# New orders in the token stage of a vision tower, and 23 unread products in four early waits of TensorE

## The chip, the cores and the metric

The kernel runs on the 8 cores of one Trainium2 chip. Each core computes 8 of the 64 images by itself; no data passes between cores. The time is the device time of the slowest core in microseconds, the median of several executions. The profile is one execution, recorded on all cores; the page of the profile is that of the slowest core, core 0.

## The reference

The reference is a tower of two layers on 64 images of 224 x 224, cut into 196 patches. What matters here is the token stage, the first half:

```
h = patches @ W.T                                      # 196 tokens, 192 wide
x = layernorm(h)
q, k, v = x @ qkv.T ; eta = sigmoid(x @ lr) / 16       # 12 heads of 16
Z1 = k @ W1 + b1                                       # one gradient step per image
g  = eta/196 * ln_fused_l2_bwd(Z1, v - k, gamma, beta) # a normalisation per head
W1n, b1n = W1 - k.T @ g, b1 - sum(g)
h += (q + layernorm_per_head(q @ W1n + b1n)) @ proj.T + bias
y = layernorm(h)
e = argmax(y @ router)                                 # one of 4 experts per token
h += gelu(y @ w1[e] + b1[e]) @ w2[e] + b2[e] + y
```

After it come softmax attention with rotary positions (L1 attention) and a soft mixture of 64 experts with 16 slots each, whose weights are streamed from memory. The change leaves both as they are.

## The kernel before

The token stage runs image by image, as a pipeline of three stages over 8 steps and a tail. In step s, image f = s is in its front (patch embedding, layernorm, the projections z, k and the learning rate), image m = s - 1 in its middle (gradient step, new W1, zbar, output projection), and image n = s - 2 in its mixture of experts. A token tile is 98 partitions times two halves, so most operations come in pairs.

Every engine has its own program, in which the order of the work is written out by hand: a function `body(f, m, n)` for GpSimd (L378), TensorE (L637), ScalarE (L798) and VectorE (L1026) calls the pieces in turn. The engines meet only at semaphores: a piece waits for a count and its last instruction raises one. An engine takes its instructions strictly in the order of its program, so a piece that waits holds everything behind it. Steps 0 and 1 have no n, and step 0 has no m either.

The pieces that the prediction speaks of, in the order of the data:

- `embed` (L440), `layernorm` and `root` give rstd on GpSimd (a power, L348); `normalise` (L82) makes xn on VectorE, `turn_x` transposes it on TensorE (L91), `xnT_out` copies it out on ScalarE.
- `project_z` in two halves and `project_kl` (L456); `z_squares` on ScalarE (L749), `z_variance` on VectorE (L880), `z_root` on GpSimd gives grstd (L348), `x_hat` on VectorE (L907).
- For image m: `gamma2_xh` on GpSimd, `less_target`, `coefficient`, `grad_in` on VectorE, `gradient` on TensorE (L489), `new_w1` on VectorE, `zbar` on TensorE (L499), `zbar_squares` on ScalarE (L774), `zbar_variance` on VectorE (L880), `zbar_root` on GpSimd gives zrstd (L348), `normalise_zbar` on VectorE makes zb, `turn_zb` (L91) and `project_out` (L521) on TensorE, `add_residual` on VectorE. `project_kl` of image f waits for `add_residual` of image m, as both use the bank KL.
- `project_q` (L479) opens the step of TensorE that follows.
- For image n: `hidden`, `router`, then `read_logits` and `choose` on VectorE (L990, nine small operations, a wait between each), `turn_chosen` on TensorE, `chosenT_out` on ScalarE, `bias`, `whole_outputs` and `shared_outputs` on TensorE, `add_bias` and `add_expert` on VectorE. `residuals` (L981) adds the normalised tokens to h; it and the operations of `choose` count one semaphore, `moe_steps`, up to 12 an image, and `turn_chosen` waits for its 11th.

Some preparation of the attention is worked into the early steps: `prepare_squares` (ScalarE, four squares of the slot matrix phi, L1421), after the step `SQUARES_STEP`; `prepare` with piece 0 (VectorE, scaled weights), piece 1 (sums of the squares, L1406), pieces 2 and 3 (phi times its roots, L1414), in the steps of `PIECES`; `prepare_roots` (GpSimd, L1428) after steps 2 and 3. `prepare_squares` waits for all five weight loads of the attention, which SyncE issues behind those of the token stage.

Before step 0 TensorE embeds image 0, waits for the identity, turns xn, multiplies weights once (`prepare`, L413) and waits for `weights_ready`, which VectorE raises after its own preparation.

The 8 banks of PSUM are Z[0], Z[1], KL, QX, GB, HB[0], HB[1] and YB.

## Time and profile before

| what | value |
|---|---|
| median of 3 runs | 745.21 us (744.99 to 798.01) |
| the profiled execution, its own time | 744.23 us |
| its span, first to last instruction of core 0 | 742.0 us |
| spans of the 8 cores | 731.1 to 742.0 us |
| mean granted clock of TensorE, core 0 | 0.951 |
| TensorE busy | 675.3 us (91%) |
| VectorE, ScalarE, GpSimd busy | 62%, 42%, 23% |

In the rows below PE is TensorE's products, PEld its loads of weights, DVE VectorE, ACT ScalarE, POOL GpSimd. A row of the timeline has the start, the duration, the engine, the line of the kernel, the operation, output and inputs, shapes and count; in brackets stands how long the engine had been idle before it and what ended that. A granted clock of 1.00 is TensorE's level of 2.4 GHz, 0.50 its level of 1.2 GHz.

### The profile page before, as it was taken

What the parts mean: (1) busy time and instruction counts of PE and PEld (TensorE: products, weight loads), DVE (VectorE), ACT (ScalarE), POOL (GpSimd) and SP (SyncE); (2) the same over time, 40 slices, a digit from 0 to 9 for tenths busy, and PEclk for the clock granted to TensorE, in tenths of its full rate; (3) what the DMA queues carried; (4) which work ended last, traced back from release to release, by engine and by line L of the source; (5) the groups of instructions that cost most, each with busy time, mean ns of one, the idle gap of its engine ahead of it and who ended that gap; (6) DMA issues with size and microseconds to landing.
All of it is one profiled execution on the core that took longest, in us unless ns stands there. A gap on an engine that the chain in (4) does not pass through costs nothing.

```text
span 742.0 us, 13612 instructions; the slowest of 8 cores (731.1 to 742.0 us)
## 1 busy us (share of the span) xinstructions
PE 675.3 (91%) x5160; PEld 576.9 (78%) x5160; DVE 457.0 (62%) x1419; ACT 312.3 (42%) x878; POOL 174.2 (23%) x174
## 2 busy tenths in 40 slices
PE   4579899999998999999999999897799989999995
PEld 3357677877777677788888888776689989999995
DVE  4336677876686548889888888866633333333326
ACT  1114143443433446575665756673343313223211
POOL 2352655465522001111111111101200111101112
PEclk9858799999999979999999999998889999999998
DMA  8100000000000090010101101011768999999422
GB/s 230 46 1 12 0 12 12 12 1 1 1 1 1 12 288 31 3 43 1 45 2 43 43 3 43 2 44 46 210 170 214 257 311 289 317 275 288 98 62 65
DMA packets 44888, 65.59 MB, mean 88 GB/s; under 512 B 2640, under 2 KB 35190, under 8 KB 44503
## 3 DMA queue, kind: packets, MB, share of 16 engines
q1 hardware_dynamic: 35240, 58.28, 27.3%
q10 hardware_dynamic: 9584, 6.45, 4.3%
q8 instruction: 41, 0.67, 0.4%
q14 instruction: 23, 0.19, 0.1%
HBM read 50.93 MB, written 7.50 MB: 79 GB/s over the span
## 4 chain that ended last, share of the span: by engine, by line
PE 66%; DVE 16%; ACT 5%; DMA 5%; POOL 5%; issue 2%; ACTq 0%; POOLq 0%; DVEq 0%; SPq 0%
PE psum L2392 7%; PE psum L2401 6%; PE psum L2361 5%; PE psum L1667 5%; PE psum L1713 4%; PE psum L1523 4%; POOL tm_zrstd L348 4%; DMA expw_x<-slots 3%; PE psum L456 3%; PE psum L2367 3%; ACT ad_weights L1813 3%; PE psum L1580 2%; PE psum L1593 2%; PE psum L91 2%; PE psum L552 2%
## 5 line engine op out<-in xcount | busy, mean ns | idle before, releaser
L2470 ACT ACTIVATE exp_hid<-psum,expw_vectors 128x128 f32<-128x128 f32 x192 | 51.3, 398 | 111.1 <-PE psum L2367 111.1
L1813 ACT ACTIVATE ad_weights<-psum,ad_npk 98x98 f32<-98x98 f32 x192 | 56.1, 397 | 30.4 <-DVE ad_npk L1959 30.4
L1469 POOL TENSOR_TENSOR ad_s_rstd<-ad_s_veps,ad_mhalf 128x2 f32<-128x2 f32 x32 | 22.6, 706 | 178.9 <-DVE ad_s_veps L2053 178.9
L2325 POOL TENSOR_TENSOR exp_y_tile<-exp_y_tile,exp_b 128x768 f32<-128x768 f32 x14 | 23.2, 1677 | 153.8 <-DMA exp_y_tile<-exp_y 153.8
L2510 DVE COPY exp_y<-psum 128x384 f32<-128x384 f32 x32 | 17.8, 557 | 60.6 <-PE psum L2392 60.6
L1667 PE MATMUL psum<-ad_d_xnT,ad_phi 96*128 96x196 f32 x256 | 52.6, 353 | 0.6 <-ACT ad_d_xnT L1840 0.6
L1713 PE MATMUL psum<-ad_d_xn,ad_d_weights 98*128 98x193 f32 x256 | 48.6, 332 | 1.6 <-ACT ad_slot_in L1860 1.6
L2401 PE MATMUL psum<-exp_y_tile,mix_weights 128*98 128x193 f32 x256 | 46.3, 330 | 0.7 <-DVE exp_acc L2527 0.7
L1667 PEld LDWEIGHTS psum<-ad_d_xnT,ad_phi 96*128 96x128 f32 x256 | 44.8, 202 | 2.1 <-ACT ad_d_xnT L1840 0.8
L456 PE MATMUL psum<-tm_w_in,tm_xnT 96*98 96x384 f32 (+3 forms) x128 | 43.2, 481 | 3.3 <-DVEq L1089 2.1
L2392 PE MATMUL psum<-expw_w,exp_hid 128*128 128x192 f32 x264 | 46.1, 328 | 0.0
L348 POOL TENSOR_TENSOR tm_zrstd<-tm_zvar,tm_mhalf 98x24 f32<-98x24 f32 x8 | 34.7, 4342 | 47.6 <-DVE tm_zvar L882 47.6
L1713 PEld LDWEIGHTS psum<-ad_d_xn,ad_d_weights 98*128 98x128 f32 x256 | 41.5, 190 | 5.6 <-issue 4.4
L2392 PEld LDWEIGHTS psum<-expw_w,exp_hid 128*128 128x128 f32 x264 | 43.2, 190 | 0.5
L2401 PEld LDWEIGHTS psum<-exp_y_tile,mix_weights 128*98 128x98 f32 x256 | 41.0, 165 | 2.3 <-issue 1.0
L1860 ACT ACTIVATE ad_slot_in<-psum,ad_s_shift,ad_s_rstd 128x192 f32<-128x192 f32 x64 | 29.7, 525 | 19.8 <-POOL ad_s_shift L1483 19.8
L1956 DVE TENSOR_REDUCE ad_peak<-psum 98x9 f32<-98x882 f32 x32 | 34.3, 1073 | 5.7 <-PE psum L1584 5.7
L348 POOL TENSOR_TENSOR tm_grstd<-tm_gvar,tm_mhalf 98x24 f32<-98x24 f32 x8 | 33.5, 4193 | 16.8 <-DVE tm_gvar L882 16.8
L1593 PE MATMUL psum<-ident,ad_weights 98*98 98x98 f32 x288 | 34.4, 253 | 2.6 <-ACT ad_weights L1813 0.9
L1523 PE MATMUL psum<-ad_w_in,ad_xnT 96*98 96x192 f32 (+3 forms) x128 | 36.7, 422 | 0.0
L2361 PE MATMUL psum<-exp_xT_a,expw_w 128*128 128x128 f32 x288 | 35.9, 283 | 0.7 <-ACT exp_hid L2470 0.7
L2361 PEld LDWEIGHTS psum<-exp_xT_a,expw_w 128*128 128x128 f32 x288 | 34.8, 199 | 1.1 <-issue 1.0
(261 smaller groups left out, 1506.8 us busy)
## 6 DMA issues: line engine op xcount, KB each, us to landing
expw_w<-in_soft_w SPq DMA_DIRECT2D x23, 1152.0 KB, 15.4
exp_w<-in_soft_w SPq DMA_DIRECT2D x9, 1152.0 KB, 13.4
expw_x<-slots SPq DMA_DIRECT2D x16, 384.0 KB, 13.0
exp_y_tile<-exp_y ACTq DMA_DIRECT2D x64, 96.0 KB, 8.2
slots<-ad_slot_in SPq DMA_DIRECT2D x7, 768.0 KB, 3.2
tm_xp<-in_patches SPq DMA_DIRECT2D x8, 196.0 KB, 2.4
tm_moe<-in_moe SPq DMA_DIRECT2D x1, 1259.0 KB, 12.3
out<-exp_acc SPq DMA_DIRECT2D x8, 147.0 KB
```

The lines of the kernel that those rows point to most:

```text
L348: nc.gpsimd.tensor_tensor(out[:], x[:], mhalf[:, 0:x.shape[1]], ALU.pow).then_inc(done, 1)
L456: mm = nc.tensor.matmul(o, xnT[f.b][0:K, c, t * TP:(t + 1) * TP], w_in[0:K, c, lo:hi], start=c == 0, stop=c == 1)
L1523: mm = nc.tensor.matmul(o, xnT[0:K, c, t * TP:(t + 1) * TP], w_in[0:K, c, lo:hi], start=c == 0, stop=c == 1)
L1593: mm = nc.tensor.transpose(ps[0:TP, j, columns], weights[:, j, columns], ident[0:TP, 0:TP])
L1667: mm = nc.tensor.matmul(ps[0:128, cols_bank(n, q), s * TOKENS:(s + 1) * TOKENS], phi[:, c, (2 * q + s) * 128:(2 * q + s + 1) * 128], d_xnT ...
L1713: mm = nc.tensor.matmul(ps[0:128, sums_bank(n, q), s * (D + 1):(s + 1) * (D + 1)], d_weights[q % 2][:, t, s * 128:(s + 1) * 128], d_xn[n % ...
L1813: ins = nc.scalar.activation(weights[:, j, columns], ps[0:TP, j, columns], ACT.Exp, bias=npk[:, h, t:t + 1])
L1956: nc.vector.tensor_reduce(peak[:, group, 2:2 + CAUSAL // TP], ps[0:TP, 0:GH, 0:CAUSAL].rearrange("p h (b k) -> p h b k", k=TP), AX_X, ALU. ...
L2361: nc.tensor.matmul(out_at(m, e), w_1[k % W1_BUFS][:, e, m * 128:(m + 1) * 128], xT_a[k % 2][:, e], start=m == 0, stop=False, skip_group_ch ...
L2392: mm = nc.tensor.matmul(ps[0:ROWS, bank, parity * D:(parity + 1) * D], hid[k % 2][:, m, e], w_2[k % W2_BUFS][:, e, m], start=m == 0, stop= ...
L2401: mm = nc.tensor.matmul(ps[0:TP, bank, t * (D + 1):(t + 1) * (D + 1)], mix_weights[:, n, tile, tokens], y_tile[tile % Y_BUFS][:, n], start ...
L2470: ins = nc.scalar.activation(hid[k % 2][:, m, e], ps[0:128, HIDS[e], m * ROWS:(m + 1) * ROWS], ACT.Gelu, bias=b_1[:, k * GE + e, m:m + 1])
```

## The change

It moves pieces within the four programs and adds products to TensorE's.

- TensorE: a new function `occupy(bank, count)` issues products of the embedding's weights with themselves, 98 x 192 from 128 rows, into a bank that is free there; nobody reads them. Eight follow the first `embed`, six stand ahead of the wait for `weights_ready`, six ahead of `turn_x` in step 1, three ahead of `gradient` in step 1.
- Step 1: `turn_x` and the first half of `project_z` of image 1 stand ahead of `gradient` of image 0, and on VectorE `layernorm` and `normalise` of image 1 around `x_hat` of image 0, which opened the work of image 0 at the end of step 0 before. GpSimd's `root` and ScalarE's `xnT_out` move along.
- From step 2 on: both halves of `project_z` come ahead of `turn_chosen`; `bias` follows `whole_outputs`, which now begins with the bank HB[1] and waits for ScalarE's copy of the turned choices ahead of YB. ScalarE's `z_squares` come ahead of `chosenT_out`. On VectorE `zbar_variance` and `residuals` come ahead of `read_logits` and `choose`; `turn_chosen` waits for the 12th count.
- The squares of phi move from the end of step 1 to the end of step 0, piece 1 of `prepare` from step 2 to step 1, behind `zbar_variance`; piece 0 follows `normalise_zbar` in step 1.
- In the tail `residuals` come ahead of `choose`.

```diff
@@ -119,8 +119,8 @@
 Experts = namedtuple("Experts", "sync gpsimd tensor scalar vector")
 
 
-PIECES = {1: (0,), 2: (1,), 3: (2,), 4: (3,)}
-SQUARES_STEP = 1
+PIECES = {3: (2,), 4: (3,)}
+SQUARES_STEP = 0
 ROOT_STEPS = {2: 0, 3: 1}
 
 
@@ -142,7 +142,7 @@
     MOE_STEPS = 12
     Y_USES = EXPERTS + 1
     HIDDEN_PARTS = 4
-    CHOSEN_STEPS = 11
+    CHOSEN_STEPS = MOE_STEPS
     memory = ExitStack()
     st = Stage(nc, memory, "tm")
     sb, sem = st.sb, st.sem
@@ -378,9 +378,10 @@
         def body(f, m, n):
 
             if n is not None: m_root(n)
+            if m is not None and m.n is FIRST: root(f)
             if m is not None: gamma2_xh(m)
             if m is not None: g_xh(m)
-            if f is not None and f.n is not FIRST: root(f)
+            if m is not None and m.n is not FIRST and f is not None: root(f)
             if m is not None: zbar_root(m)
             if f is not None: z_root(f)
 
@@ -442,6 +443,11 @@
             if 1 in tiles:
                 mm.then_inc(tok_done, 1)
 
+        def occupy(bank, count):
+
+            for _ in range(count):
+                nc.tensor.matmul(bank[0:TP, 0:D], w_tok[:, 0, 0:TP], w_tok[:, 0], start=True, stop=True)
+
         def turn_x(f):
 
             pe.wait_ge(xn_done, f.n + 1)
@@ -606,7 +612,7 @@
 
         def output_places(pair):
 
-            return (YB, WHOLE[2 * pair]), (HB[1 - pair], WHOLE[2 * pair + 1])
+            return (HB[1 - pair], WHOLE[2 * pair + 1]), (YB, WHOLE[2 * pair])
 
         def whole_outputs(n, pair):
 
@@ -615,6 +621,8 @@
             else:
                 pe.wait_ge(y_used, n.n * Y_USES + 2)
             for out, b in output_places(pair):
+                if pair == 0 and out is YB:
+                    pe.wait_ge(m_xnT_done, 2 * n.n + 2)
                 for t in range(TT):
                     nc.tensor.matmul(out[0:TP, t * D:(t + 1) * D], hidT[:, b, t * TP:(t + 1) * TP], w_2[:, b],
                                      start=t == 0, stop=False, skip_group_check=True)
@@ -623,7 +631,7 @@
 
             shared = (1, 4)[pair]
             for t in range(TT):
-                for half, (out, b) in enumerate(output_places(pair)):
+                for half, (out, b) in enumerate(reversed(output_places(pair))):
                     rows = slice(half * KB, (half + 1) * KB)
                     mm = nc.tensor.matmul(out[0:TP, t * D:(t + 1) * D], hidT[rows, shared, t * TP:(t + 1) * TP], w_2[rows, shared],
                                           start=False, stop=True, skip_group_check=True)
@@ -643,17 +651,22 @@
             if n is not None and n.n == FIRST: pe.wait_ge(moe_in, 16)
             if n is not None: hidden(n)
             if n is not None: router(n)
+            if m is not None and m.n is FIRST:
+                occupy(HB[0], 6)
+                turn_x(f)
+                project_z(f, 0)
+                occupy(HB[0], 3)
             if m is not None: gradient(m)
             if m is not None: skip_out(m)
             if n is not None: last_hidden_pair(n)
             if m is not None: zbar(m)
-            if f is not None and f.n is not FIRST: turn_x(f)
+            if f is not None and f.n > 1: turn_x(f)
             if n is not None: last_hidden_blocks(n)
-            if f is not None: project_z(f, 0)
+            if f is not None and f.n != 1: project_z(f, 0)
+            if f is not None: project_z(f, 1)
             if n is not None: turn_chosen(n)
-            if f is not None: project_z(f, 1)
+            if n is not None: whole_outputs(n, 0)
             if n is not None: bias(n)
-            if n is not None: whole_outputs(n, 0)
             if m is not None: turn_zb(m)
             if n is not None: shared_outputs(0)
             if m is not None: project_out(m)
@@ -661,9 +674,11 @@
             if f is not None: project_kl(f)
 
         embed(image(FIRST))
+        occupy(HB[0], 8)
         pe.wait_ge(ident_in, 16)
         turn_x(image(FIRST))
         prepare()
+        occupy(Z[1], 6)
         pe.wait_ge(weights_ready, 1)
         att = attention.tensor(pe)
         for step in range(IMAGES):
@@ -803,12 +818,13 @@
             if n is not None and n.n == FIRST: act.wait_ge(moe_in, 16)
             if n is not None: gelu(n, 1, (0, 2))
             if n is not None: gelu(n, 2, (1, 3))
+            if m is not None and m.n is FIRST: xnT_out(f)
             if m is not None: zbar_squares(m)
-            if f is not None and f.n is not FIRST: xnT_out(f)
+            if f is not None and f.n > 1: xnT_out(f)
             if n is not None: gelu(n, 3, (4,))
             if n is not None: gelu(n, 4, (5,))
+            if f is not None: z_squares(f)
             if n is not None: chosenT_out(n)
-            if f is not None: z_squares(f)
             if m is not None: zbT_out(m)
             if f is not None: z_out(f)
             if f is not None: kl_out(f)
@@ -1028,27 +1044,33 @@
             if f is not None: early = Steps(dve, early_steps, f.n * EARLY_STEPS) if f.n is not FIRST else first_early
             if m is not None: late = Steps(dve, late_steps, m.n * LATE_STEPS)
             if n is not None: moe = moe_own[n.n]
+            if step == 1:
+                layernorm(f, early)
+                x_hat(m)
+                normalise(f)
             if n is not None: m_normalise(n)
             if m is not None: less_target(m)
             if m is not None: coefficient(m, late)
             if m is not None: grad_in(m, late)
-            if f is not None and f.n is not FIRST: layernorm(f, early)
+            if f is not None and step > 1: layernorm(f, early)
             if m is not None: new_w1(m, late)
-            if f is not None and f.n is not FIRST: normalise(f)
+            if f is not None and step > 1: normalise(f)
+            if m is not None: zbar_variance(m, late)
+            if step == 1: attention.prepare(dve, 1)
+            if n is not None: residuals(n, moe)
             if n is not None: read_logits(n)
             if n is not None: choose(n, moe)
-            if m is not None: zbar_variance(m, late)
-            if n is not None: residuals(n, moe)
             if f is not None: z_variance(f, early)
             for piece in PIECES.get(step, ()):
                 attention.prepare(dve, piece)
             if m is not None: normalise_zbar(m)
+            if step == 1: attention.prepare(dve, 0)
             if n is not None: add_bias(n, moe)
             if n is not None: add_expert(n, 0)
             if n is not None: add_expert(n, 1)
             if m is not None: add_residual(m)
             if m is not None: m_layernorm(m, moe_own[m.n])
-            if f is not None: x_hat(f)
+            if f is not None and f.n is not FIRST: x_hat(f)
             if n is not None: add_expert(n, 2)
             if n is not None: add_expert(n, 3)
             assert f is None or early.n == EARLY_STEPS
@@ -1104,8 +1126,8 @@
         att.fold_shift()
         read_logits(before)
         new_w1(last, late)
+        residuals(before, moe)
         choose(before, moe)
-        residuals(before, moe)
         att.rotate_terms(0, 1)
         zbar_variance(last, late)
         att.rotate_terms(0, 0)
@@ -1127,8 +1149,8 @@
         att.layernorm(1)
         att.normalise(1)
         read_logits(last)
+        residuals(last, moe)
         choose(last, moe)
-        residuals(last, moe)
         att.weightsT_last(0, 0)
         att.peaks(0, 1)
         add_bias(last, moe)
```

## Rows read from the trace of the kernel before

**Rows 1.** Spans and mean granted clock of the cores: core 4

```profile
core 4: 739.0 us, clock 0.947
```

**Rows 2.** Core 0 by stretches: us, busy (x count) of PE, PEld, DVE, ACT, POOL; clock, DMA

```profile
37.00:48.00 11.00, 10.43 (x33) 6.80 (x31) 2.79 (x9) 1.30 (x3) 4.86 (x2) 0.50 0.01 1
```

**Rows 3.** Timeline of core 0, first 62 us: start us, us, what, idle before

```profile
12.30 0.86 PE L91 MATMUL psum<-ident,tm_xn 98*96 98x98 f32 x4 [3.38 <-DVE tm_xn L82]
...
17.14 0.36 DVE L1082 TENSOR_TENSOR tm_w_qp<-psum,tm_ttt_weights 1x192 f32<-1x192 f32 x1 [1.73 <-PE psum L426]
...
19.21 6.99 PE L456 MATMUL psum<-tm_w_in,tm_xnT 97*98 97x384 f32 x16 [2.10 <-DVEq L1089]
...
30.15 0.63 DVE L907 TENSOR_TENSOR tm_xh<-tm_zt,tm_grstd 98x192 f32<-98x192 f32 x2 [4.34 <-POOL tm_grstd L348]
...
36.07 1.62 PE L489 MATMUL psum<-tm_g,tm_k 98*97 98x96 f32 x8 [7.24 <-DVE tm_g L934]
...
37.13 0.69 POOL L348 TENSOR_TENSOR tm_rstd<-tm_veps,tm_mhalf 98x2 f32<-98x2 f32 x1 [3.47 <-DVE tm_veps L76]
...
51.79 0.89 PE L91 MATMUL psum<-ident,tm_zb 98*96 98x98 f32 x4 [3.54 <-DVE tm_zb L958]
...
56.77 3.04 PE L456 MATMUL psum<-tm_w_in,tm_xnT 97*98 97x204 f32 x8 [0.65 <-DVE h L964]
...
60.34 1.68 ACT L1421 ACTIVATE ad_slot_in<-ad_phi 96x512 f32<-96x512 f32 x3
```

**Rows 4.** The chain that ended last, core 0: start us, us, what

```profile
19.21 5.45 PE psum L456 x8
...
76.13 3.91 DVE ad_phi_sum L1406 x4
```

**Rows 5.** Timeline of core 0, step 2 and a settled step

```profile
80.76 0.89 PE L91 MATMUL psum<-ident,tm_zb 98*96 98x98 f32 x4 [3.50 <-DVE tm_zb L958]
...
91.36 1.50 PE L479 MATMUL psum<-tm_xnT,tm_ttt_weights 97*96 97x196 f32 x8
...
144.13 0.93 PE L489 MATMUL psum<-tm_g,tm_k 98*97 98x96 f32 x8
...
147.80 0.49 ACT L774 ACTIVATE tm_zsq<-psum 98x384 f32<-98x384 f32 x1 [3.38 <-PE psum L499]
...
148.78 0.55 DVE L880 TENSOR_REDUCE tm_zvar<-tm_zsq 98x24 f32<-98x384 f32 x1
...
154.66 0.54 PE L91 MATMUL psum<-ident,tm_zb 98*96 98x98 f32 x4 [0.66 <-DVE tm_zb L958]
...
161.03 1.50 PE L479 MATMUL psum<-tm_xnT,tm_ttt_weights 97*96 97x196 f32 x8
```

**Rows 6.** Waits of TensorE on core 0, 93 to 207 us: total, times, longest

```profile
PE psum L91 <- DVE tm_zb L958: 3.3, 5, 0.7
```

**Rows 7.** The chain of core 4, first steps

```profile
18.08 4.63 PE psum L456 x8
...
51.64 3.04 PE psum L456 x8
```

**Rows 8.** Timeline of core 4, step 2, TensorE alone

```profile
74.94 0.54 PE L91 MATMUL psum<-ident,tm_zb 98*96 98x98 f32 x4 [3.50 <-DVE tm_zb L958]
...
82.98 1.50 PE L479 MATMUL psum<-tm_xnT,tm_ttt_weights 97*96 97x196 f32 x8
```

**Rows 9.** project_q (L479) on core 0, then core 4: ns min/median/max, first and last start

```profile
L479 PE MATMUL psum<-tm_xnT,tm_ttt_weights x64: 327/329/534, 26.0 to 208.6; 97*96 97x196 f32 x32, 96*96 96x196 f32 x32
...
L479 PE MATMUL psum<-tm_xnT,tm_ttt_weights x64: 327/329/534, 23.9 to 200.3; 97*96 97x196 f32 x32, 96*96 96x196 f32 x32
```

**Rows 10.** Two operations of DVE with two inputs in SBUF, core 0

```profile
L918 DVE SCALAR_TENSOR_TENSOR tm_coef<-tm_coef,tm_grstd x8: 182/656/660, 33.0 to 209.7; 98x24 f32<-98x24 f32 x8
...
L1948 DVE TENSOR_TENSOR ad_qk<-ad_rot_c,ad_att_weights x16: 548/551/559, 223.9 to 451.4; 98x384 f32<-98x384 f32 x16
```

**Rows 11.** Timeline of core 0, GpSimd in the tail of the token stage

```profile
222.30 4.16 POOL L348 TENSOR_TENSOR tm_zrstd<-tm_zvar,tm_mhalf 98x24 f32<-98x24 f32 x1 [10.80 <-DVE tm_zvar L882]
```

## The prediction

> **What bounds the kernel now.** I read the spans of the cores first: core 0 ends last, with the span of 742.0 us; core 4 ends at 739.0 [rows 1]. Then the stretches of the token stage: from 37 to 48 us TensorE is busy, but at a granted clock of 0.50, its level of 1.2 GHz [rows 2]. The timeline shows why: in the first steps TensorE waits 3.38, 2.10, 7.24 and 3.54 us [rows 3], and its products afterwards run at half rate; a wait of 3.50 us in step 2 does the same [rows 5]. The settled steps from 93 us on are nearly full: the waits list holds 3.3 us of TensorE there in five steps of 23 us, 0.7 us each [rows 6]. The granted clock of the first 25 us reads 1.00, yet the eight products of project_z take 5.45 us [rows 4], twice what they take later; there I go by the durations and call it the lower level. Last I compared cores: core 4 issues its last project_q 8.3 us before core 0 (200.3 against 208.6) [rows 9] and yet ends only 3 us before it. What follows that point takes 742.0 - 208.6 = 533.4 us on core 0 and 739.0 - 200.3 = 538.7 us on core 4. So a gain in the first steps has to be worked out for both cores, as the one that gains less may then end last.
>
> The profiled execution took 744.23 us, its span is 742.0: 2.2 us lie around it. The median of the runs is 745.21, 0.1% above it; I work from the profile.
>
> **The products that nobody reads.** There are 8 + 6 + 6 + 3 = 23, 192 columns wide. project_z's, 384 wide, took 5.45 / 8 = 0.68 us each at the lower level [rows 4]; so these cost 0.34 us there and 0.17 at the upper. The first eight (2.7 us at most) lie in the wait of 3.38 us ahead of turn_x, which DVE's xn ends; 0.7 us is left. The next six (2.0 or 1.0 us) lie in the wait of 2.10 us ahead of project_z: a cover just as long as they are at the lower level. The last nine lie in the 7.24 us ahead of gradient. They write banks that are written with a fresh start later on the same engine, so nobody waits for them. I cost them at 0; with all covers gone they would cost 23 x 0.34 = 7.8 us. What they are to give is the upper level for the products behind them.
>
> **Step 0.** project_z's eight products took 5.45 us on core 0 and 4.63 us on core 4 [rows 4, 7]; at the upper level half of 5.45, 2.7 us. That saves 2.7 and 1.9 us. If TensorE is up already at prepare, DVE's wait of 1.73 us for its products [rows 3] goes too, and weights_ready comes up to 1.7 us earlier. Ends: 0 and 1.7; cores start at different points against the clock's changes, so I take about the middle, 0.8. Step 0 gives 3.5 us on core 0, 2.7 on core 4.
>
> **Step 1, from the end of project_z to project_kl(1).** On core 0 this is 19.21 + 5.45 = 24.66 to 56.77, 32.1 us; on core 4 22.71 to 51.64, 28.9 us [rows 3, 4, 7]. In the new order:
> - squares, variance and GpSimd's root until x_hat can start: 30.15 - 24.66 = 5.5 us, as before.
> - layernorm of image 1 now stands ahead of x_hat on DVE, and its input comes from ScalarE behind the four squares of phi, which moved from step 1 to step 0 and whose wait for the last weights moves with them, ahead of q_out and h_out. Layernorm alone is 1.1 us (it began as gradient's wait ended, and the root after it started at 37.13); the squares take 2.3 us (three in 1.68 [rows 3]), and if all of that showed it would be 2.9, as the products ahead of h_out hide 0.5. I take 1.7.
> - x_hat to gradient: 36.07 - 30.15 = 5.9 us, and 0.6 us because normalise(1) now competes with GpSimd's gamma2 product: 6.5.
> - gradient, new_w1, zbar and its square at the upper level, as in a settled step, from 144.13 to 147.80 + 0.49 = 148.29 [rows 5]: 4.2 us; 0.7 for the variance: 4.9.
> - then DVE does the sums of phi (3.91 us, moved here from step 2 [rows 4], 4.2 with their last add) while GpSimd's root runs (4.16 [rows 11]); then z_variance 0.8 and normalise_zbar 0.6: 5.6 us. TensorE is idle for some five us here and falls to the lower level, as it did in the 3.54 us of before.
> - turn_zb to project_kl, at the lower level as before: 56.77 - 51.79 = 5.0 us.
>
> Sum 29.2 us: 2.9 less on core 0, 0.3 more on core 4, which had been the quicker one here. Where TensorE also falls in the gap ahead of turn_x(1), some 3 us, this grows by about 2 us; that is in the range.
>
> **Step 2.** The sums of phi are gone from DVE, where the chain led through them (76.13 us [rows 4]) to zb and turn_zb. Of the wait of 3.50 us [rows 5] about 0.3 is left, as in the settled steps below: 3.2 us saved. From turn_zb to the next project_q core 0 then needed 91.36 - 80.76 = 10.6 us, core 4 82.98 - 74.94 = 8.0, a settled step 161.03 - 154.66 = 6.4 [rows 5, 8]: without the fall 4.2 and 1.7 us. Step 2 gives 7.4 us on core 0, 4.9 on core 4. GpSimd's root of phi still stands behind z_root in its queue; step 3 carried the same one, and took no longer than the others.
>
> **Steps 3 to 7.** TensorE's one wait is for zb [rows 6]. zbar's square was ready at 148.29 but DVE took it up at 148.78, behind choose [rows 5]; now it comes first, 0.46 us sooner. In steps 3 and 4 the product with phi stands before normalise_zbar and eats half of it: 0.2 + 0.2 + 3 x 0.46 = 1.8 us. choose now ends some 2.5 us later (variance, residuals and DVE's wait for the square come before it); turn_chosen moved behind the second half of project_z and is reached 1.4 us later, when before it had 1.1 us to spare: nothing waits. The added wait of TensorE, ahead of the half that goes to YB, is for ScalarE's copy of the turned choices, which now follows z_squares; bias and turn_zb queue behind it. The four products of the other half lie between, 0.7 us; if the copy comes later than that, the 0.3 us that TensorE still waits for zb hide it. No DMA is issued by a step that moved. z_squares ahead of chosenT_out, bias behind the whole outputs and their swapped halves move the same work within the same sum: 0, with 0.2 us a step either way. The swaps in the tail stand beside waits that last longer: 0.
>
> **Sum.** Core 0: 3.5 + 2.9 + 7.4 + 1.8 = 15.6, so 726.4 us. Core 4: 2.7 - 0.3 + 4.9 + 1.8 = 9.1, so 729.9 us. The kernel's time is that of the slowest: 729.9 + 2.2 = 732 us, 1.8% under 745.21. Core 4's fate is meant as a pattern: any core may draw it.
>
> **Rivals.** *The clock stays up all through step 1.* Then turn_zb to project_kl and project_kl itself halve, some 3 us more, and the late part may be kinder to the slowest core: 727 us. For it: the nine products in the gap. Against it: nothing fills the five us behind zbar.
>
> *The products don't do what they are for*, being too few or too early. Step 0 saves nothing, step 1 costs core 4 some 4 us more (new order, old clock), and only steps 2 to 7 give, 6.7 us on core 4: 739 + 4.3 - 6.7 + 2.2 = 739 us. For it: 2.10 us of cover is short. Against: core 4's project_z was quicker than core 0's by 0.8 us without any help.
>
> *Slower: choose waits for GpSimd.* The new order puts choose, small operations of DVE with two inputs in SBUF, under GpSimd's long root. coef's operation of that kind takes 656 ns beside a GpSimd product and 182 ns at its shortest [rows 10]. If each root held DVE so, choose would end 3.5 us later, turn_chosen would stop TensorE, and turn_zb come 3 us later than before in each of six steps: 18 us against the 7.3 gained elsewhere on core 4 (9.1 less 1.8), so 739 + 10.7 + 2.2 = 752 us, up to 775 if the clock falls each time. It decides from 1.2 us a step on. Against it: ad_qk, two SBUF inputs of 98x384, first ran at 223.9, inside a root of 222.30 to 226.46, and its longest is 559 ns with a median of 551 [rows 10, 11]; so the root doesn't hold DVE. The Trainium skill ("SBUF — State Buffer", section "Who interferes with whom") says that a DVE instruction with two SBUF inputs contends with a GpSimd one that reads SBUF, and that whoever came first has the port for its whole instruction; by that rule the result is this rival's. The row of coef agrees with it, that of ad_qk doesn't, and the measurement decides.
>
> **How the numbers follow.** Forecast 732 us, chance 0.60, own range 727 to 737. Clock all up, 727 us: 0.22. Products without effect, 739 us: 0.12. Choose held, 752 us: 0.06. Range 724 to 739: it takes in the first two rivals and step 1's 2 us. About 2% is what a measurement of this kernel can tell from no change, 730.3 us on the fast side. A quarter of the forecast (0.15) and nine tenths of the first rival (0.20) lie below it: faster 0.35. Slower by over 2% (760) is half of the last rival, 0.03; the rest, 0.62, is within 2%.
>
> **What would show it.** Right: the 5.45 us of project_z fall to about 3; gradient starts around 33 to 34 us; the wait ahead of turn_zb grows to 5 us in step 1 and nearly vanishes in step 2; project_q of step 3 at 75 to 78 us on both cores instead of 83 and 91; the wait for zb in steps 3 to 7 is near 1.5 us. Wrong: project_z still above 4.5 us, DVE's choose over 0.3 us an operation, a ScalarE that waits for weights ahead of h_out, or a core whose late part takes over 539 us.

## The result, and the profile after

The changed kernel takes 728.64 us (median of 6 runs, 725.88 to 816.36); the kernel before took 745.1 on the same chip. The ratio is 0.9772, with a 95% interval of 0.9749 to 0.9795: 2.3% faster. The few runs far above the others are disturbed ones, which the ratios leave out. The profiled execution took 729.39 us; its span of 727.2 is that of core 5.

Spans and mean granted clock of four cores after [rows 1]:

```profile
core 0: 723.4 us, clock 0.962
...
core 3: 726.8 us, clock 0.963
core 4: 723.5 us, clock 0.961
core 5: 727.2 us, clock 0.965
```

Core 0 gave up 18.6 us, core 4, the pattern of the forecast, 15.5. The timeline of core 0 answers to [rows 3, 5] (L449 are the unread products, L1443 the squares of phi):

```profile
14.38 2.12 PE L449 MATMUL psum<-tm_w_tok 128*98 128x192 f32 x12
...
16.87 4.22 PE L462 MATMUL psum<-tm_w_in,tm_xnT 97*98 97x384 f32 x16 [0.38 <-DVEq L1111]
...
23.09 1.67 ACT L1443 ACTIVATE ad_slot_in<-ad_phi 96x512 f32<-96x512 f32 x3 [1.34 <-DMA ad_mhalf<-in_mhalf]
...
27.08 0.63 DVE L923 TENSOR_TENSOR tm_xh<-tm_zt,tm_grstd 98x192 f32<-98x192 f32 x2
...
29.29 0.54 PE L91 MATMUL psum<-ident,tm_xn 98*96 98x98 f32 x4 [3.61 <-DVE tm_xn L82]
...
30.40 2.88 PE L462 MATMUL psum<-tm_w_in,tm_xnT 97*98 97x384 f32 x4 [0.57 <-ACT tm_xnT L758]
...
33.07 2.13 PE L449 MATMUL psum<-tm_w_tok 128*98 128x192 f32 x6
...
34.99 1.51 PE L495 MATMUL psum<-tm_g,tm_k 98*97 98x96 f32 x8
...
45.66 0.89 PE L91 MATMUL psum<-ident,tm_zb 98*96 98x98 f32 x4 [5.31 <-DVE tm_zb L974]
...
50.65 3.04 PE L462 MATMUL psum<-tm_w_in,tm_xnT 97*98 97x204 f32 x8 [0.65 <-DVE h L980]
...
71.76 0.54 PE L91 MATMUL psum<-ident,tm_zb 98*96 98x98 f32 x4 [0.35 <-DVE tm_zb L974]
...
78.12 1.50 PE L485 MATMUL psum<-tm_xnT,tm_ttt_weights 97*96 97x196 f32 x8
```

The reader is to see four things. The wait ahead of project_z is 0.38 us, where it was 2.10. In step 1 TensorE still waits 3.61 us ahead of turn_x, and what follows, half of project_z, takes 2.88 us; the three unread products behind it take 2.13 us, and gradient starts only as they end. (A row counts two records for each product here: x12 are the six, x6 the three.) The 5.31 us ahead of turn_zb are the forecast's. In step 2 the wait is 0.35 us, where it was 3.50.

The chain of core 0, two pieces that answer to [rows 4]:

```profile
16.87 2.84 PE psum L462 x8
...
40.38 3.90 DVE ad_phi_sum L1428 x4
```

project_z halved, and the sums of phi stand in the chain of step 1 now, not in that of step 2. The stretches of core 0 (us, busy and count of PE, PEld, DVE, ACT, POOL, then granted clock, DMA share, GB/s) answer to [rows 2]:

```profile
30.50:36.00 5.50, 5.50 (x17) 3.91 (x18) 2.53 (x5) 0.00 (x0) 0.28 (x1) 0.50 0.00 0
37.00:43.00 6.00, 3.16 (x18) 1.89 (x16) 4.35 (x8) 1.04 (x3) 2.54 (x1) 1.00 0.00 0
44.00:57.00 13.00, 10.12 (x31) 8.24 (x32) 9.70 (x33) 1.86 (x6) 7.64 (x6) 0.50 0.00 0
60.00:210.00 150.00, 147.26 (x969) 118.12 (x967) 112.37 (x376) 61.22 (x143) 82.05 (x46) 1.00 0.02 6
```

TensorE fell twice, behind the wait for turn_x and behind the wait for zb, and then not again in the token stage. The fall of before in step 2 is gone; there core 0 had this stretch:

```profile
80.00:89.00 9.00, 8.24 (x32) 6.49 (x34) 4.73 (x18) 2.52 (x4) 5.46 (x4) 0.50 0.00 0
```

On core 3 the first wait was 2.69 us and it didn't fall there.

TensorE's waits on core 0 from 78 to 192 us, five settled steps [rows 6]:

```profile
PE psum L91 <- DVE tm_zb L974: 2.0, 5, 0.5
```

project_q on cores 0, 4, 5 and 3: ns min/median/max, first and last start [rows 9]:

```profile
L485 PE MATMUL psum<-tm_xnT,tm_ttt_weights x64: 327/329/534, 20.9 to 193.5; 97*96 97x196 f32 x32, 96*96 96x196 f32 x32
...
L485 PE MATMUL psum<-tm_xnT,tm_ttt_weights x64: 327/329/534, 20.4 to 192.6; 97*96 97x196 f32 x32, 96*96 96x196 f32 x32
...
L485 PE MATMUL psum<-tm_xnT,tm_ttt_weights x64: 327/329/534, 21.1 to 193.9; 97*96 97x196 f32 x32, 96*96 96x196 f32 x32
...
L485 PE MATMUL psum<-tm_xnT,tm_ttt_weights x64: 327/329/534, 20.9 to 189.0; 97*96 97x196 f32 x32, 96*96 96x196 f32 x32
```

The last project_q of core 0 came 15.1 us sooner, that of core 4 7.7. What follows it took 723.4 - 193.5 = 529.9, 530.9, 533.3 and, on core 3, 537.8 us. Core 3 was 4.9 us ahead of core 5 here and ended 0.4 us before it. Below, the tail starts with the first of the eight products of that project_q, 1.2 us earlier, and late parts are counted from there.

An operation of choose on core 0 (ns min/median/max, first and last start):

```profile
L1016 DVE TENSOR_TENSOR tm_chosen<-tm_chosen,tm_left x24: 161/162/164, 67.8 to 226.7; 98x2 f32<-98x2 f32 x24
```

GpSimd's root of that step runs from 66.71 for 4.41 us; the first of these operations lies in it and takes no longer than the last.

### The profile page after: what moved, and what is told of

The parts are those of the page before. It is cut to its first block, busy times and chain, and to the rows that moved or that the text cites. A ratio compares the mean times of both kernels' runs of the same rounds, so it can differ in the third digit from the quotient of the medians.

```text
span 727.2 us, 13704 instructions; the slowest of 8 cores (717.5 to 727.2 us)
## 1 busy us (share of the span) xinstructions
PE 673.0 (93%) x5206; PEld 579.2 (80%) x5206; DVE 458.2 (63%) x1419; ACT 312.7 (43%) x878; POOL 174.2 (24%) x174
## 4 chain that ended last, share of the span: by engine, by line
PE 68%; DVE 14%; ACT 6%; DMA 5%; POOL 4%; issue 3%; SPq 0%; POOLq 0%; ACTq 0%; DVEq 0%
PE psum L2414 8%; PE psum L2423 6%; PE psum L2383 5%; PE psum L1689 5%; PE psum L1735 4%; PE psum L1545 4%; DMA expw_x<-slots 3%; PE psum L462 3%; POOL tm_zrstd L348 3%; PE psum L2389 3%; ACT ad_weights L1835 3%; PE psum L1602 2%; PE psum L1615 2%; PE psum L558 2%; PE psum L91 2%
## 5 line engine op out<-in xcount | busy, mean ns | idle before, releaser
L462 PE MATMUL psum<-tm_w_in,tm_xnT 96*98 96x384 f32 (+3 forms) x128 | 38.3, 445 | 1.6 <-DVE h L980 0.6
## 6 DMA issues: line engine op xcount, KB each, us to landing
exp_w<-in_soft_w SPq DMA_DIRECT2D x9, 1152.0 KB, 13.7
```

The source lines that it names most:

```text
L462: mm = nc.tensor.matmul(o, xnT[f.b][0:K, c, t * TP:(t + 1) * TP], w_in[0:K, c, lo:hi], start=c == 0, stop=c == 1)
```

## The experiments

Theory A, by the prediction's steps: the products buy step 0 (TensorE at the upper level for project_z), the orders buy the stall of step 2 and some of each settled step, and what stays is TensorE's idle time in step 1 with the falls behind it. The kernel before ran beside each group on the same chip.

**The orders without the products.** The four calls of `occupy` are taken out.

```diff
-        occupy(HB[0], 8)
-        occupy(Z[1], 6)
-                occupy(HB[0], 6)
-                occupy(HB[0], 3)
```

> The changed kernel without its 23 unread products; all new orders stay. Theory A (the products give TensorE its upper level in step 0, as predicted): the eight products of project_z take 4.6 to 5.5 us again instead of 2.8, weights_ready comes about 1.5 us later, and the time is 3 to 4 us above the changed kernel's 728.6: about 732. Theory B (the orders carry all of the gain, the clock rises by itself soon enough): 728 to 729, with project_z slower but that loss hidden behind the wait for the loads of the attention's weights.

733.08 us, 0.983 of before (0.9797 to 0.9863). Ahead of project_z the 2.10 us are back, and project_q of step 1 starts at 24.1 to 26.3 us instead of 20.0 to 21.2. Of these 4 us about 2 are left at the start of the tail (193.4 us on average of the cores, 191.5 with the products). Two differences go with the rest: ScalarE's squares of phi don't wait for their weights here, where they waited 0.4 to 2.1 us in the changed kernel, and gradient starts 0.3 us behind its input, where it took 1.9 to 2.2 us on seven cores with three products ahead of it. The time is the one of theory A, and the orders are most of the gain.

**The products without the orders.** The kernel before with eight, six and, ahead of the gradient, nine products.

```diff
         embed(image(FIRST))
+        occupy(HB[0], 8)
...
         prepare()
+        occupy(Z[1], 6)
...
+            if m is not None and m.n is FIRST: occupy(HB[0], 9)
             if m is not None: gradient(m)
```

> The kernel before with 8 + 6 products in the same first two waits and 9 in its wait of 7.2 us ahead of gradient; no order is changed. Theory A: step 0 gains 3.5 us on every core, step 1 some 2 us where gradient and new_w1 then run at the upper level, step 2 keeps its wait of 3.5 us and the fall after it: 739 to 741. Theory B (the products do little by themselves): 744 to 745, as the slowest core is one whose clock rose early anyway.

742.45 us, 0.9956 (0.9931 to 0.9982). In the timeline of core 0 project_z has its 0.38 us, and step 2 its old wait:

```profile
17.22 4.22 PE L461 MATMUL psum<-tm_w_in,tm_xnT 97*98 97x384 f32 x16 [0.38 <-DVEq L1097]
...
76.22 0.89 PE L91 MATMUL psum<-ident,tm_zb 98*96 98x98 f32 x4 [3.50 <-DVE tm_zb L966]
```

The time lies between the two theories. So 0.4% for the products, 1.7% for the orders, 2.3% together.

**Without the three products ahead of gradient.**

```diff
                 project_z(f, 0)
-                occupy(HB[0], 3)
             if m is not None: gradient(m)
```

> The changed kernel without the three products ahead of gradient in step 1. Theory A (on the seven cores of eight whose clock fell in the wait ahead of turn_x these three stand on the path at the lower level, 0.36 us each, as gradient's data had been ready 1.9 us before): gradient starts 1.0 us sooner there, time 727.5 to 728. Theory B (they bring the clock's rise forward, so that what follows them would be later without them): gradient starts sooner, but zbar and its square come 1 to 2 us later than in the changed kernel, time 729 to 731.

732.67 us, 0.9834 (0.9784 to 0.9885): not told apart from the changed kernel, whose interval it overlaps. Gradient starts at most 0.3 us behind its complete input, where it took 1.9 to 2.2 us on seven cores, so the three did stand in its way. But the tail starts at 189.8 to 192.3 us, hardly sooner: on core 0 the granted clock then stays at 0.50 through zbar, and turn_zb comes at 45.67 us as with them. Three cores drew late parts of 538 us and more. Between the two theories this run doesn't decide.

**The sums of phi back in step 2.**

```diff
-PIECES = {3: (2,), 4: (3,)}
-SQUARES_STEP = 0
+PIECES = {2: (1,), 3: (2,), 4: (3,)}
+SQUARES_STEP = 1
...
-            if step == 1: attention.prepare(dve, 1)
```

> The changed kernel with the squares and the sums of phi back in steps 1 and 2, where they were before. Theory A (as predicted: their sums on VectorE hold zb in step 2, and TensorE falls to its lower level after that wait): the wait ahead of turn_zb in step 2 is 3.3 to 3.8 us again instead of 0.4, project_q of step 3 comes 4 to 7 us later, less 0.5 to 1.5 us that step 1 gains; time 732 to 735. Theory B (the new orders alone would have hidden the sums, as zbar's variance comes first): wait under 1.5 us, time 729 to 730.

738.05 us, 0.9882 (0.9843 to 0.9921). The timeline of core 0 has the wait of step 2 again:

```profile
72.13 0.89 PE L91 MATMUL psum<-ident,tm_zb 98*96 98x98 f32 x4 [3.46 <-DVE tm_zb L974]
```

project_q of step 2 starts 1 to 5 us sooner, 3.0 on average, that of step 3 1.5 to 6 us later, 3.6 on average, and so does the tail. The wait is theory A's; the time is longer than it had, as the late parts were 5 us longer on average in this profile, for a reason that no run shows. Half of the change's gain hangs on the move of the squares and their sums. The move has a price in step 1 too: without it the wait ahead of turn_x is 1.83 us on every core, not 2.7 to 4.3, and three cores fell behind it instead of seven.

**VectorE's order in a step undone.** The logits are read and the experts chosen ahead of zbar's variance and the residuals, and `CHOSEN_STEPS` is 11 again, in the steps and the tail.

```diff
-            if m is not None: zbar_variance(m, late)
-            if step == 1: attention.prepare(dve, 1)
-            if n is not None: residuals(n, moe)
             if n is not None: read_logits(n)
             if n is not None: choose(n, moe)
+            if m is not None: zbar_variance(m, late)
+            if step == 1: attention.prepare(dve, 1)
+            if n is not None: residuals(n, moe)
```

> VectorE's order in a step as before the change: the logits are read and the experts chosen ahead of zbar's variance and of the residuals (and the count that the next order needs). Theory A (the new order takes the last wait out of the settled step): the wait for zb in the steady steps is about 0.66 us again instead of 0.50 and a settled step costs 0.3 to 0.45 us more, over five steps 1.5 to 2.2 us, so the token stage ends about 2 us later and the time is 730.5 to 731. Rival (the settled step is shorter because of TensorE's own order of whole_outputs, or through the earlier roots): the steps stay at 22.8 to 22.9 us and the time at 728.6.

744.63 us, 0.9962 (0.9933 to 0.9992), against 727.65 for the changed kernel beside it: not 2 us but 17. The waits of core 0 in the settled steps, then two stretches of it:

```profile
PE psum L91 <- DVE tm_zb L974: 4.1, 5, 0.8
```

```profile
121.00:143.00 22.00, 21.56 (x144) 17.43 (x140) 15.67 (x56) 9.10 (x22) 10.85 (x8) 1.00 0.04 11
145.50:148.50 3.00, 3.00 (x11) 2.64 (x10) 2.14 (x10) 0.99 (x1) 1.35 (x1) 0.50 0.00 0
```

A settled step takes 23.23 us, as before the change, and 22.94 to 22.77 in the changed kernel; that is the 0.3 to 0.45 us expected. What neither theory had: behind the wait of 0.8 us TensorE now falls in one settled step or two on six of the eight cores, and each such step takes 24.91 us. Cores 0, 4, 5 and 6 fall in step 2 as well, about 2 us more. The tail starts 2.5 to 9.5 us later than on the same core of the changed kernel beside it, 6.0 on average, and two cores drew late parts of 537 and 538 us. The edit undoes the order in the tail as well; the two cores without a fall between 205 and 300 us have late parts of 527.4 and 524.3 us, the three of the changed kernel beside it 526.9 to 527.7, so that part costs nothing that shows.

**VectorE's order alone, in the kernel before.** The reverse edit in the old kernel.

> The kernel before with VectorE's order of the changed kernel alone (zbar's variance and the residuals ahead of reading the logits and choosing, in the steps and in the tail); TensorE, ScalarE and GpSimd in the old orders. Theory A (VectorE's order and TensorE's go together: VectorE chooses later, so TensorE has to turn the chosen experts later): zb is ready 0.3 to 0.8 us sooner in a step, but the old order of TensorE turns the chosen experts ahead of project_z(1) and waits for them there 0.3 to 1 us; a settled step takes 23.2 us or more, the time is 744 to 748. Rival (VectorE's order is the whole gain of the settled steps): a settled step takes 22.8 to 22.9 us, the time 741 to 743.

747.21 us, 1.0023 (1.0002 to 1.0044). The waits of core 0 from 93 to 209 us:

```profile
PE psum L595 <- DVE tm_chosen L1000: 5.1, 5, 1.0
PE psum L91 <- DVE tm_zb L958: 1.0, 2, 0.5
```

The wait for zb shrinks and one for the chosen experts takes its place. A settled step takes 23.53 us, and 24.3 in steps 3 and 4; six settled steps over four cores have a fall besides. Theory A holds. In a settled step neither order gives anything without the other: TensorE's alone takes 23.23 us in the run above, VectorE's alone 23.53. TensorE must reach turn_chosen later if VectorE chooses later.

**Both gaps of step 1 filled, then longer.** Fourteen products ahead of turn_x(1), fourteen ahead of turn_zb(0), none ahead of gradient; then eighteen and sixteen.

```diff
-                occupy(HB[0], 6)
+                occupy(HB[0], 14)
                 turn_x(f)
                 project_z(f, 0)
-                occupy(HB[0], 3)
...
+            if m is not None and m.n is FIRST: occupy(HB[0], 14)
             if m is not None: turn_zb(m)
```

> In step 1 fourteen unread products instead of six ahead of turn_x(1), fourteen ahead of turn_zb(0), none ahead of the gradient: both waits that precede a fall of the granted clock in the changed kernel are full. Theory A (the two falls come from the two idle waits and all that they cost is TensorE work at the lower level): the granted clock stays at 1.0 from 20 to 60 us, project_z(1,0) takes 1.5 us instead of 2.9, project_out, project_kl and project_q of step 1 1.5 each instead of 2.8 to 3.0; project_q of step 2 starts 4 to 5 us sooner than in the changed kernel (48 to 49.5 us), the tail starts 3 to 5 us sooner, the time is 723 to 726. Rival (the earlier end of the token stage moves the falls of the late part and is eaten there, as where the tail of core 3 starts 5 us ahead of the others and its span is no shorter): the tail starts sooner, the time stays at 727 to 730. Third: the waits aren't what the clock falls for, it falls at 30 and 43 us again, and the time is 728 to 731.

729.52 us, 0.9729 (0.966 to 0.9797): the interval decides nothing. Core by core: on core 0, whose wait ahead of turn_x was gone, the granted clock never fell between 20 and 60 us, project_q of step 2 started at 48.9 us and core 0 ended at 715.1. Six cores fell at 31.6 to 33.2 us, with 0.41 to 1.84 us of the wait left (1.18 on core 5); core 3, with 0.60 us left, fell only at 45.5. So the length of this wait alone doesn't say who falls; ahead of gradient, where the three products are gone, up to 1.27 us of waiting came back.

> As the run that filled both gaps of step 1, with eighteen products ahead of turn_x(1) instead of fourteen (there seven cores still idled about 1.2 us ahead of it and fell at 32 us, and the one that idled not at all never fell) and sixteen ahead of turn_zb(0). Theory A: the granted clock stays at 1.0 through step 1 on nearly all cores, project_q of step 2 starts at 48 to 50 us on all (52 to 54.5 in the changed kernel), the tail at 185.5 to 187.5 us (188 to 193), and with late parts of 524 to 535 us the time is 718 to 724, 0.960 to 0.970 of the kernel before. Rival (the token stage's gain is eaten in the late part): the tail at 186 us, late parts of 532 to 540 us, the time 727 to 729. Third (the clock falls for something else than the idle wait): falls at about 32 us again, the tail at 188 to 189 us and the time as with fourteen, 722 to 730.

729.0 us, 0.9757 (0.9716 to 0.9798). (With fourteen, six cores had fallen at 32 us, not seven.) Now five cores don't fall in step 1 and start the tail at 185.3 to 186.3 us, 6 to 7 us sooner than the same cores of the changed kernel (core 3, early there, 2), and nothing of it shows in the time. Core 0 by stretches:

```profile
24.00:49.00 25.00, 20.98 (x124) 17.66 (x123) 17.45 (x52) 5.70 (x13) 12.77 (x8) 1.00 0.03 8
221.00:234.00 13.00, 13.00 (x67) 9.59 (x67) 2.48 (x5) 5.44 (x15) 0.00 (x0) 0.50 0.01 1
236.00:247.00 11.00, 9.55 (x86) 6.19 (x84) 8.03 (x24) 4.93 (x17) 0.70 (x1) 1.00 0.20 50
248.50:261.50 13.00, 12.58 (x74) 10.98 (x69) 4.16 (x11) 4.00 (x10) 0.00 (x0) 0.50 0.99 299
```

Step 1 is at the upper level throughout, and two long falls follow in the tail and in the attention's start; its late part is 542.7 us, and the eight are 535.1 on average against 530.6. The rival holds: the gain is eaten there. Whether the earlier end brings these falls or chance does, this run doesn't show.

**Only the first gap filled**, fourteen products ahead of turn_x(1).

> Fourteen unread products ahead of turn_x(1), none ahead of the gradient and none ahead of turn_zb. Theory A: no fall at about 30 us, the gradient starts at 32 to 33.5 us instead of 35, the fall at about 43 us stays; project_q of step 2 starts 1.5 to 3 us sooner than in the changed kernel (about 50 to 51.5 us, as on core 3 of it), the tail 1.5 to 3 us sooner, the time is 725.5 to 727.5. Rival (the step waits for ScalarE and VectorE whatever TensorE's clock is): project_q of step 2 starts at 52 to 53.5 us and the time is 728 to 729.5.

730.64 us, 0.9763 (0.9721 to 0.9805). All eight cores fell, at 32 to 35 us instead of 30; project_q of step 2 started at 53.2 to 55.0 us. Fourteen left 0 to 1.6 us of the wait ahead of turn_x. Cores 0 and 3 had none of it left and fell all the same, in the 1.14 and 1.26 us that TensorE waited ahead of gradient; core 0 of the run with both gaps filled had the same two waits and didn't fall. Fourteen here give nothing; and as the fall came anyway, the run doesn't decide between the theories. What the number of products does is seen over all runs: with fourteen, 14 of 16 cores fell at 31 to 35 us, with eighteen 3 of 24.

**The changed kernel again**, beside these.

> The changed kernel itself once more, for its time and its late part beside the others on one chip: 728.6 us by every theory, and 726 to 731 with what two chips differ by. If the late part of a core is a matter of chance, its cores show other late parts than the first time (531.1, 525.2, 528.1, 538.9, 532.1, 534.5, 529.1, 525.9); if it follows from when the token stage ends, the same ones within 2 us.

727.65 us, 0.9748 (0.97 to 0.9797). Its late parts are 524.8, 528.5, 530.4, 527.7, 529.3, 526.9, 527.6 and 531.0 us: core 3's is 11 us shorter, core 5's 8 us, core 7's 5 us longer. The late part of a core differs from one execution of the same kernel to the next; below that is called a draw.

**The late gaps filled too.** In the tail of the changed kernel every core waits alike (core 0, 214 to 252 us):

```profile
PE psum L91 <- DVE ad_xn L82: 1.2, 2, 0.6
PE psum L1602 <- DVE ad_weightsT L1989: 1.2, 1, 1.2
PE psum L1632 <- DVE ad_weightsT L1989: 0.7, 1, 0.7
PE psum L552 <- ACT tm_m_xnT L799: 0.6, 1, 0.6
...
```

Eight products (ident by ident) go into the three waits from 241 to 250 us, on top of the eighteen and sixteen; in a further run six more into those from 212 to 217.

```diff
         att.turn_scores(0, 2)
+        pe.wait_ge(y_used, Y_USES * (IMAGES - 1) + 3)
+        occupy_late(4)
         att.scores(0, 3)
...
         att.turn_scores(0, 3)
+        occupy_late(2)
         att.values(0, 3)
+        occupy_late(2)
         att.turn_x(2)
```

> The run before it with eight more unread products (ident by ident, 98x128x128, into bank HB[1]) in the late part, where all cores idle alike: four ahead of scores(0,3) (1.19 us at 241.5 us of the changed kernel), two ahead of values(0,3) (0.72) and two ahead of attention's turn_x(2) (0.71). Theory A (the granted clock falls at 243 to 250 us because of these three waits, and each such fall costs its core 3 to 5 us): no fall between 240 and 265 us on any core, late parts of 524 to 530 us on all, the time 2 to 5 us under that of the run with the gaps of step 1 alone. Rival (the late part differs between cores by the falls at 217 to 235 us, or by something other than TensorE's clock): falls at 243 to 250 us again or none of them, late parts of 524 to 535 us as before and the time within 1.5 us of the run beside it.

727.09 us, 0.9721 (0.9681 to 0.9761). No core falls between 240 and 265 us, where five of eight did in the run without these; four still fall at 220 us and have late parts of 533 to 539 us, the other four 527 to 531. That no fall at 243 to 250 is left is shown; by the time alone it isn't told from the run beside it.

> The run with the late gaps filled, with six more unread products (98x128x128): two ahead of m_turn_x(last) and two ahead of hidden(last) into HB[1], two ahead of attention's turn_x(1) into GB, where every core idles 0.46, 0.57 and 0.64 us at 212 to 217 us and four of eight then fell at 220 us until 234 (late parts of 533 to 539 us on them, 527 to 530 on the four that didn't fall, in the run without these six). Theory A (the falls at 220 us come from these waits, and they are the rest of what differs between cores): no fall between 215 and 235 us on any core, late parts of 525 to 531 us, spans of 711 to 718, the time 715 to 720, 0.958 to 0.966 of the kernel before. Rival (what is filled at one place comes back at the next wait): no fall at 220 us, but falls at another place after 230 us that were not there, late parts up to 535 us, the time 722 to 727. Third (the waits of 0.5 us are not what it falls for): falls at 220 us on some cores again, the time 724 to 728.

722.81 us, 0.9699 (0.9678 to 0.9719): the fastest version. Its interval doesn't meet the changed kernel's first one (0.9749 to 0.9795) and overlaps the wider second (0.97 to 0.9797); by the two ratios it is 0.5 to 0.8% faster than the changed kernel. From the run with eighteen and sixteen alone (0.9716 to 0.9798) and from the run before it (0.9681 to 0.9761) the intervals don't separate it. Its core 3 over the same stretches as above:

```profile
24.00:49.00 25.00, 22.73 (x137) 19.69 (x136) 17.90 (x54) 5.48 (x16) 14.76 (x9) 1.00 0.04 9
221.00:234.00 13.00, 12.95 (x126) 9.63 (x121) 6.51 (x15) 6.48 (x20) 0.00 (x0) 1.00 0.01 2
236.00:247.00 11.00, 9.90 (x108) 7.08 (x103) 7.15 (x22) 4.25 (x12) 0.70 (x1) 1.00 0.94 289
248.50:261.50 13.00, 12.57 (x114) 9.02 (x112) 9.07 (x24) 6.69 (x23) 0.69 (x1) 1.00 0.60 189
```

It ends at 709.8 us. Four cores don't fall at all between 205 and 300 us, with late parts of 524 to 527 us; four fall at 219 us, three of them for 3.4 us and one for 13.7, with late parts of 531 to 535. The one wait left there, 0.51 us for ScalarE, stands right ahead of these falls, but the four other cores have it too. With falls at that place again the expected 715 to 720 were missed: the falls are the third theory's, the time is the rival's.

## Why the prediction came out as it did

732 us were forecast, 728.64 measured: the mechanism held and sizes were off, some of them against each other. Faster by over 2% had been given a chance of 0.35 only, and that is what came. Core 0 and core 4, each step against before:

| step | forecast, core 0 / 4 | measured |
|---|---|---|
| step 0, to the end of project_z | 3.5 / 2.7 | 5.0 / 3.5 |
| step 1, to project_kl(1) | 2.9 / -0.3 | 1.2 / -1.5 |
| step 2, to project_q of step 3 | 7.4 / 4.9 | 7.1 / 3.7 |
| steps 3 to 7 | 1.8 / 1.8 | 1.9 / 2.0 |
| start of the tail | 15.6 / 9.1 | 15.2 / 7.7 |
| what follows on the slowest core | 538.7, as core 4 had it | 533.3 on core 5 |

- Step 0: project_z halved as worked out (2.84 us against 2.7). Undersized was weights_ready: I took 0.8 us between 0 and 1.7, and project_z began 19.21 - 16.87 = 2.3 us sooner on core 0. Without the products it is back where it was.
- Products at 0: right for the first twenty, wrong for the last three. Their cover of 7.24 us is where turn_x and half of project_z went, so the three stood on the path: on core 0 gradient's input was complete at 33.14 us and gradient started at 34.99. The forecast price of one was half of what it is: six take 2.12 us at the upper level and three 2.13 at the lower, 0.35 and 0.71 us each, where 0.17 and 0.34 were forecast. The forecast divided project_z's 5.45 us by its eight records, and each unread product leaves two. The first fourteen hid in their waits even so. The six ahead of turn_x were too few to keep TensorE up over the 3.61 us behind them.
- Step 1: 30.9 us against 29.2. x_hat came 7.4 us behind project_z (7.2 forecast; the squares did wait 1.34 us for their weights, which the prediction had named as a sign of error, but the 1.7 us for them covered it; they take back part of what step 0 gained), gradient 7.9 us behind x_hat instead of 6.5, turn_zb 10.7 behind that (10.5), project_kl 5.0 (5.0). Gradient's input was complete 6.1 us behind x_hat; the rest is half of project_z and the three products, run at the lower level behind the wait for turn_x. That fall the text priced at 2 us and left in the range; it came on seven of eight cores. Core 3, which didn't fall there, started gradient 0.05 us behind its input.
- Step 2: the stall went, and with the sums of phi put back it returned at 3.46 us. Core 4 gained 1.2 us less than forecast.
- Steps 3 to 7: the size was right, the comparison too narrow. The wait for zb is 2.0 us in five steps, not 1.5. Against the kernel before, the two orders together are worth 0.3 to 0.46 us a step; against TensorE's new order without it, VectorE's is worth 17 us. Of these, 6.0 are there by the start of the tail on average, steps that are longer and steps with falls; the rest lies in the late parts of the slowest cores, and no run shows how much of that is chance.
- The late part: this is the term that was mis-sized most, by 5.4 us. I carried core 4's 538.7 us over as a pattern and gave it to the core with the latest start that the sum left. It is a draw. In all fourteen profiles, 112 cores, I took the time at the lower level between 205 and 300 us from the granted clock: 27 cores had none and late parts of 527.6 us on average, 21 cores had 27.3 us and 538.7. A straight line over that time and the time at the lower level afterwards gives 0.46 us for each us of either, and leaves a scatter of 1.8 us of 4.6. Core 3 drew the two long falls after the change and had the earliest start; so the worst of both didn't meet. That the time came out only 3.4 us under the forecast is in part luck: the slowest core started its late part 2.7 us later than the sum had it (193.9 against 191.2) and took 5.4 us less for it.

Of the rivals, "the clock stays up all through step 1" gave 727 us, nearer to the measured time than the forecast, and did not happen: the falls at 30 and 44 us are there. Where it did happen, on five of eight cores with eighteen and sixteen products, the time was 729.0. "Products without effect" falls with project_z's 2.84 us. "Choose held by GpSimd" falls with the 161 to 164 ns above: the first of them lies inside the root. The Trainium skill ("SBUF — State Buffer", section "Who interferes with whom") has a VectorE instruction with two SBUF inputs contend with a GpSimd one that reads SBUF, and calls the ports that they share an exclusive lock; that the first holds them for its whole instruction it states beside VectorE's two-port modes. By that rule choose would have waited for the end of the root; this row doesn't agree, and the measurement decides.

What stays open: why some cores fall at about 220 us and others not, with the same waits to 0.03 us. With eighteen and sixteen products in step 1 it was six of eight in one profile and four in the next; no run here separates the start of the tail from chance.

## What to carry to other kernels

A few tenths of a us of waiting on TensorE, where it is nearly full, cost more than themselves here, through the lower clock behind them; so price an order against the other orders of the same change as well as against the kernel before. Work that has to be done somewhere belongs where it delays least: by the run that put them back, the squares and sums of phi cost about 3 us in step 1 and, a step later, about 6.5, the fall behind their wait included. A time that is the maximum over eight cores moves with the worst draw, so a gain ahead of a stretch with falls of its own can be lost there, as the 4.5 us of the run with eighteen and sixteen were.

## What the runs showed that was not expected

- Taking 4.5 us out of the token stage on average, 6 to 7 on four cores, left the time where it was (729.0 us, ratio 0.9757); with fourteen short products more in the late part it was 722.81 (0.9699, on another chip; the two intervals just touch).
- With a TensorE wait of 0.81 us in each settled step, in place of 0.36 to 0.49, it fell in 11 of 40 settled steps over eight cores, where it had fallen in none; with the 0.67 us of the kernel before it fell in none either, with VectorE's order alone, whose waits are up to 1.0 us, in 6.
- The late part grows by nearly half of the time at the lower level, 0.46 us a us over 112 cores, also in stages where TensorE waits for other engines now and then. The Trainium skill ("TensorE: Matmul & The Clock Gate", section "Terms") puts the penalty at about the throttled time multiplied by one minus the granted share of the clock, here by one half; the 0.46 agrees with it.
